# The up-projection of eight experts on two halves of the TensorE array, with the bias added in the gelu

**Profile.** The page is one execution under the profiler, slowest core; times in us unless marked ns, Lnnn a source line. Parts: engine busy times, 40 slices in busy tenths (PEclk is TensorE's granted clock), DMA queues, the critical chain, the costliest instruction groups (busy, mean ns, idle before and its releaser), DMA issues.

```text
span 160.6 us, 6929 instructions
## 1 busy us (share of the span) xinstructions
PE 143.7 (89%) x2930; PEld 125.2 (78%) x2930; DVE 120.3 (75%) x332; ACT 100.0 (62%) x294; POOL 20.2 (13%) x43
## 2 busy tenths in 40 slices
PE   6999978999945699999999999999776999999984
PEld 2728746565534599988999999999775989998883
DVE  0053999997886899999999999999945347754732
ACT  2306283855832999999999999999782032403310
POOL 7962603150000000000000000000001010100100
PEclk9999999999995569999999999999955579999999
DMA  5990000000000000000000000000000000000000
GB/s 159 367 273 22 0 0 6 0 6 0 0 4 0 0 4 4 4 4 4 0 0 4 0 0 0 0 4 4 4 2 0 4 0 8 4 8 0 12 8 4
DMA packets 2320, 3.71 MB, mean 23 GB/s; under 512 B 902, under 2 KB 1277, under 8 KB 2302
## 3 DMA queue, kind: packets, MB, share of 16 engines
q1 hardware_dynamic: 1808, 2.63, 5.6%
q10 hardware_dynamic: 494, 0.80, 1.5%
HBM read 3.30 MB, written 0.14 MB: 21 GB/s over the span
## 4 chain that ended last, share of the span: by engine, by line
PE 48%; DVE 38%; issue 6%; ACT 4%; POOL 1%; DVEq 0%; POOLq 0%
PE ps L1007 12%; DVE bd L260 8%; DVE qbd L260 8%; PE ps L1066 7%; PE ps L1090 6%; PE ps L948 4%; PE ps L1118 4%; DVE x L700 3%; DVE q L710 3%; PE ps L860 3%; DVE score L614 2%; PE ps L908 2%; ACT mixbd L515 2%; PE ps L840 2%; DVE hidm L802 1%
## 5 line engine op out<-in xcount | busy, mean ns | idle before, releaser
L409 ACT ACTIVATE bd<-x,cst 119x272 f16<-119x272 f16 (+1 forms) x63 | 30.5, 530 | 0.3 <-DVE x L694 0.2
L260 DVE TENSOR_TENSOR bd<-x,blocks 119x1360 f16<-119x1360 f16 (+1 forms) x35 | 29.6, 848 | 0.0
L1007 PE MATMUL ps<-q,qbd 119*128 119x34 f16 (+1 forms) x960 | 29.2, 178 | 0.2 <-issue 0.2
L1007 PE MATMUL ps<-x,bd 119*128 119x34 f16 (+1 forms) x960 | 28.1, 180 | 0.5 <-DVE bd L260 0.5
L1007 PEld LDWEIGHTS ps<-x,bd 119*128 119x128 f16 (+1 forms) x960 | 27.5, 97 | 1.0 <-DVE bd L260 0.9
L1007 PEld LDWEIGHTS ps<-q,qbd 119*128 119x128 f16 (+1 forms) x960 | 27.5, 96 | 0.3 <-issue 0.3
L409 ACT ACTIVATE qbd<-q,cst 119x272 f16<-119x272 f16 (+1 forms) x54 | 26.5, 536 | 0.1
L260 DVE TENSOR_TENSOR qbd<-q,blocks 119x1360 f16<-119x1360 f16 (+1 forms) x30 | 25.4, 846 | 0.0
L523 ACT ACTIVATE hid<-ps 128x476 f32<-128x476 f32 (+1 forms) x10 | 5.3, 534 | 21.5 <-PE ps L1090 21.3
L350 POOL TENSOR_TENSOR rstd<-powarg,exponent 119x1 f32<-119x1 f32 (+1 forms) x5 | 2.8, 552 | 113.5 <-DVE powarg L770 113.5
L992 PE MATMUL ps<-units,times 119*128 119x170 f16 (+1 forms) x60 | 14.3, 239 | 1.6 <-DVE x L694 1.5
(11 more groups left out here) (131 smaller groups left out, 246.5 us busy)
## 6 DMA issues: line engine op xcount, KB each, us to landing
x_sb<-x_l_dram SPq DMA_DIRECT2D x4, 357.0 KB, 6.3
p<-p_dram SPq DMA_DIRECT2D x2, 256.0 KB, 8.6
p<-p_dram ACTq DMA_DIRECT2D x1, 320.0 KB, 7.5
cst<-cst_dram ACTq DMA_DIRECT2D x1, 303.5 KB, 4.0
x_sb<-x_l_dram SPq DMA_DIRECT2D x1, 204.0 KB, 8.5
p<-p_dram SPq DMA_DIRECT2D x1, 192.0 KB, 2.6
p<-p_dram ACTq DMA_DIRECT2D x1, 130.5 KB, 5.6
out_dram<-res SPq DMA_DIRECT2D x4, 29.8 KB
```

The lines of the kernel that those rows point to most:

```text
L260: return engine_tt(dst[r, t, :, :, 0:n * ROWS].rearrange("p s h (g c) -> p (s h) g c", c=ROWS), src[r, t].rearrange("p s h c -> p (s h) c" ...
L409: last = nc.scalar.activation(dst[r, t, :, :, ROWS * g:ROWS * g + ROWS].rearrange("p s h c -> p (s h) c"), src[r, t].rearrange("p s h c -> ...
L1007: last = mm(out, spread_parts[r, t, i, k, :], parts[r, t, :, k, :], start=False, stop=(k == HEADS - 1 and i + j == 2))
```

**Timings so far.**

| | before |
|---|---|
| median of 3 runs | 161.41 us (160.76 to 161.99) |
| profiled execution, its own time | 162.51 us |
| profiled execution, span | 160.6 us |
| PE busy | 143.7 us (89%) |
| PE weight loads busy | 125.2 us (78%) |
| DVE busy | 120.3 us (75%) |
| ACT busy | 100.0 us (62%) |
| mean granted TensorE clock | 0.926 |

**Computes.**

```python
gate_scores = x @ Wg + bg                      # x: layernorm of h2, (512, 64)
_, idx = jax.lax.top_k(gate_scores, K)         # K = 2 of E = 8 experts
mask = jax.nn.one_hot(idx, E).sum(axis=-2)
h = jax.nn.gelu(jnp.einsum('td,edh->teh', xf, W1) + b1[None], approximate=False)   # 8 x (64 -> 128)
y = jnp.einsum('teh,ehd->ted', h, W2) + b2[None]
out = jnp.einsum('ted,te->td', y, mf)
```

**Modification.** The weights of experts 4-7 are loaded to partitions 64 to 127, so that experts 0-3 use array rows 0-63 and experts 4-7 rows 64-127; the eight matmuls are issued in turn, low and high, ahead of the transpose of the picks. The normalised tokens are written twice side by side, so that the transpose yields them on both halves, and ScalarE copies each half. The bias b1 is loaded by itself, transposed once before the iterations, and added by ScalarE in the gelu, which becomes one instruction for each expert instead of one for four.

```diff
-            sp.dma_start(p65[0:D, col65["w1"][0]:], p65_in[0:D, col65["w1"][0]:]).then_inc(ffn_loaded, 16)
+            sp.dma_start(p65[0:D, lo:mid], p65_in[0:D, lo:mid]).then_inc(ffn_loaded, 16)
+            sp.dma_start(p65[D:2 * D, mid:hi], p65_in[0:D, mid:hi]).then_inc(ffn_loaded, 16)
+            sp.dma_start(b1[:, :], p65_in[D:D + 1, lo:hi].rearrange("o (e h) -> (o e) h", h=HIDDEN)).then_inc(b1_loaded, 16)
...
+            act.wait_ge(b1_done, 1)
+            nc.scalar.copy(b1T[:, :], bank(B_IDLE, HIDDEN, EXPERTS)).then_inc(b1T_ready, 1)
...
-                nc.scalar.activation(hid[:, t % 2, 4 * half:4 * half + 4, 0:R[t]],
-                                     bank(B_UP + half, HIDDEN, 4 * R[t]).rearrange("p (e n) -> p e n", e=4),
-                                     ACT.Gelu).then_inc(hid_ready, 1)
+                for k in range(4):
+                    e = 4 * half + k
+                    last = nc.scalar.activation(hid[:, t % 2, e, 0:R[t]],
+                                                ps[:, B_UP + half, k * R[t]:(k + 1) * R[t]],
+                                                ACT.Gelu, bias=b1T[:, e:e + 1])
+                last.then_inc(hid_ready, 1)
...
                 nc.scalar.copy(zT[0:D, t, 0:R[t]], bank(B_MISC, D, R[t])).then_inc(zT_ready, 1)
+                nc.scalar.copy(zT2[D:, t, 0:R[t]], ps[D:, B_MISC, 0:R[t]]).then_inc(zT_ready, 1)
...
-                ts(zn[r, t, :], h2[r, t, :], moments[r, t, 0:1], rstd[r, t, 0:1], ALU.subtract, ALU.mult
+                ts(zn[r, t], h2[r, t, None, :].broadcast_to([R[t], 2, D]), moments[r, t, 0:1], rstd[r, t, 0:1], ALU.subtract, ALU.mult
...
-                pe.wait_ge(zT_ready, t + 1)
+                pe.wait_ge(zT_ready, 2 * (t + 1))
...
-            def up(t, half):
+            def up(t):
                 if t >= 1:
-                    pe.wait_ge(hid_ready, 2 * (t - 1) + half + 1)
+                    pe.wait_ge(hid_ready, 2 * t)
                 for k in range(4):
-                    last = mm(ps[:, B_UP + half, k * R[t]:(k + 1) * R[t]], w1[:, 4 * half + k, :],
-                              zT[:, t, 0:R[t]], start=True, stop=True)
-                last.then_inc(up_done, 1)
+                    low = mm(ps[:, B_UP, k * R[t]:(k + 1) * R[t]], w1[0:D, k, :], zT[0:D, t, 0:R[t]],
+                             start=True, stop=True)
+                    high = mm(ps[:, B_UP + 1, k * R[t]:(k + 1) * R[t]], w1[D:, 4 + k, :], zT2[D:, t, 0:R[t]],
+                              start=True, stop=True)
+                low.then_inc(up_done, 1)
+                high.then_inc(up_done, 1)
...
-                    up(s - 2, 0)
+                    up(s - 2)
                     turn_picks(s - 2)
-                    up(s - 2, 1)
                     picks(s - 2)
```

More of the change, by code:

```diff
@@ L167, in vit_layer @@
         farr = sb("farr", [128, 4, RMAX], BF16)
-        zn = sb("zn", [RMAX, TILES, D])
+        zn = sb("zn", [RMAX, TILES, 2, D])
         zT = sb("zT", [128, TILES, RMAX])
+        zT2 = sb("zT2", [128, TILES, RMAX])
+        b1 = sb("b1", [EXPERTS, HIDDEN])
+        b1T = sb("b1T", [HIDDEN, EXPERTS])
         gate = sb("gate", [RMAX, EXPERTS])
@@ L202, in vit_layer @@
         p119_loaded, cst_loaded, ffn_loaded = sem("p119_loaded"), sem("cst_loaded"), sem("ffn_loaded")
-        bias_loaded, tokb_loaded = sem("bias_loaded"), sem("tokb_loaded")
+        bias_loaded, tokb_loaded, b1_loaded, b1_done = (sem(n) for n in (
+            "bias_loaded", "tokb_loaded", "b1_loaded", "b1_done"))
         stored = sem("stored")
@@ L237, in vit_layer @@
         cols_ready, gram_read, at_ready = sem("cols_ready"), sem("gram_read"), sem("at_ready")
-        zT_ready, hid_ready = sem("zT_ready"), sem("hid_ready")
+        zT_ready, hid_ready, b1T_ready = sem("zT_ready"), sem("hid_ready"), sem("b1T_ready")
         pool_setup, rstd_ready, rstd2_ready, base_ready, base_step = (sem(n) for n in (
@@ L270, in vit_layer @@
         block = ctx.enter_context(nc.Block())
-        fills = [("exponent", exponent[:], -0.5), ("xnT", xnT[:], 0.0), ("p65", p65[D:, :], 0.0),
+        fills = [("exponent", exponent[:], -0.5), ("xnT", xnT[:], 0.0), ("p65", p65[D:, 0:col65["w1"][0]], 0.0),
                  ("wvo", wvo[D:, :], 0.0), ("units", units[:, :, 0, :], 0.0), ("units", units[:, :, HEADS + 1, :], 0.0), ("kT", kT[:], 0.0),
@@ L290, in _ @@
             sp.dma_start(p119[:, D:], p119_in[:, D:]).then_inc(p119_loaded, 16)
-            sp.dma_start(p65[0:D, col65["w1"][0]:], p65_in[0:D, col65["w1"][0]:]).then_inc(ffn_loaded, 16)
+            lo, hi = col65["w1"]
+            mid = (lo + hi) // 2
+            sp.dma_start(p65[0:D, lo:mid], p65_in[0:D, lo:mid]).then_inc(ffn_loaded, 16)
+            sp.dma_start(p65[D:2 * D, mid:hi], p65_in[0:D, mid:hi]).then_inc(ffn_loaded, 16)
+            sp.dma_start(b1[:, :], p65_in[D:D + 1, lo:hi].rearrange("o (e h) -> (o e) h", h=HIDDEN)).then_inc(b1_loaded, 16)
             sp.dma_start(p128[:, col128["w2"][0]:], p128_in[:, col128["w2"][0]:]).then_inc(ffn_loaded, 16)
             sp.wait_ge(pool_setup, filled("p65"))
-            bias_row = slice(col65["wg"][0], n65)
+            bias_row = slice(*col65["wg"])
             sp.dma_start(p65[D:D + 1, bias_row], p65_in[D:D + 1, bias_row]).then_inc(bias_loaded, 16)
@@ L522, in gelu @@
                     act.wait_ge(hidm_ready, 2 * (t - 1))
-                nc.scalar.activation(hid[:, t % 2, 4 * half:4 * half + 4, 0:R[t]],
-                                     bank(B_UP + half, HIDDEN, 4 * R[t]).rearrange("p (e n) -> p e n", e=4),
-                                     ACT.Gelu).then_inc(hid_ready, 1)
+                if t == 0 and half == 0:
+                    act.wait_ge(b1T_ready, 1)
+                for k in range(4):
[4 more added lines that the diff above has]
+                last.then_inc(hid_ready, 1)
             def pick_out(t):
@@ L969, in _ @@
                     project(s)
+            pe.wait_ge(b1_loaded, 16)
+            pe.wait_ge(at_ready, TILES - 1)
+            nc.tensor.transpose(bank(B_IDLE, HIDDEN, EXPERTS), b1[:, :], ident[0:EXPERTS, 0:EXPERTS]).then_inc(b1_done, 1)
             pe.wait_ge(peak_ready, 1)
@@ L1073, in turn_z @@
                     pe.wait_ge(pickT_ready, 2 * t)
-                nc.tensor.transpose(bank(B_MISC, D, R[t]), zn[0:R[t], t, :], ident[0:R[t], 0:R[t]]
-                                    ).then_inc(zt_done, 1)
+                nc.tensor.transpose(bank(B_MISC, 2 * D, R[t]), zn[0:R[t], t].rearrange("p s d -> p (s d)"),
+                                    ident[0:R[t], 0:R[t]]).then_inc(zt_done, 1)
             def gates(t):
@@ L1079, in gates @@
                     pe.wait_ge(bias_loaded, 32)
-                    pe.wait_ge(ffn_loaded, 32)
+                    pe.wait_ge(ffn_loaded, 48)
                     pe.wait_ge(pool_setup, filled("zT"))
-                pe.wait_ge(zT_ready, t + 1)
+                pe.wait_ge(zT_ready, 2 * (t + 1))
                 mm(bank(B_MISC, R[t], EXPERTS), zT[:, t, 0:R[t]], wg, start=True, stop=True
                    ).then_inc(gate_done, 1)
-            def up(t, half):
+            def up(t):
                 if t >= 1:
-                    pe.wait_ge(hid_ready, 2 * (t - 1) + half + 1)
+                    pe.wait_ge(hid_ready, 2 * t)
                 for k in range(4):
-                    last = mm(ps[:, B_UP + half, k * R[t]:(k + 1) * R[t]], w1[:, 4 * half + k, :],
-                              zT[:, t, 0:R[t]], start=True, stop=True)
-                last.then_inc(up_done, 1)
+                    low = mm(ps[:, B_UP, k * R[t]:(k + 1) * R[t]], w1[0:D, k, :], zT[0:D, t, 0:R[t]],
[4 more added lines that the diff above has]
+                high.then_inc(up_done, 1)
             def turn_picks(t):
```

**After the run.**

| | before | after |
|---|---|---|
| median (lowest to highest) | 161.61 us (160.76 to 161.99) | 179.16 us (178.89 to 181.55) |
| runs | 4 | 4 |
| profiled execution, span | 160.6 us | 177.6 us |
| mean granted TensorE clock | 0.926 | 0.801 |
| PE busy | 143.7 us | 155.5 us |

What follows compares the result with a forecast made beforehand. TensorE's fixed order set the end before; ScalarE was then to end each full tile's waits. Four tiles losing 2.4 us, plus the second token copy, less the last tile's 0.6, gave about +2.2: 163.6 us, range 160.2 to 167.0.

Steps and rivals of the forecast that it cites:

- the longer chain through ScalarE: In each full tile, four gelus, the picks' copy and four more gelus on ScalarE end the waits, costing about 0.6 us.
- the sum over the tiles: Four full tiles lose 2.4 us, the second token copy adds, the last tile gives back: together about +2.2 us.
- 0.94 us for the up-projection: All eight experts of a full tile take about 0.94 us if both array halves work at the same time.
- 0.94 for half of the down-projection: The second half of a full tile's down-projection, last work term in its forecast chain, takes 0.94 us.
- The two halves of the array do work at once: In the up-projection, both array halves working together would take 0.9 us of TensorE time off each full tile.
- ScalarE then ends the wait for the picks: After the up-projection, ScalarE runs gelus 0-3, the picks' copy (0.23 us), then gelus 4-7, and ends the waits.
- four gelus: Four single-expert gelus on ScalarE take 1.1 to 1.35 us instead of 0.57 for the wide one.
- The forecast chain of a full tile: From the end of attention through up-projection, gelus, picks' copy, hidm product and half the down-projection: 5.4 us, before 4.77.
- The second copy of the tokens: Adds about 0.2 us in each of the two steps whose gates waited for the first copy.
- The last tile: Gives back about 0.6 us, because choosing experts covers its up-projection and first gelus.
- That the halves don't overlap: Rival in the up-projection: the first gelu waits for all 1.83 us, time about 167 us; no separate chance given.
- That short gelus hide behind other work: Rival: gelus follow at 0.2 us or less, ScalarE hides again, time near 159 us; no separate chance given.

**Why the prediction was wrong.**

The main cause of the 17.6 us is TensorE's clock. It falls to 1.2 GHz near 117 us in both kernels: before, at 116.8 us, while TensorE waited between the pseudo-inverse and the attention; after, at 117.1 us, 0.7 us into the attention behind that wait. In the kernel before it came back to 2.4 GHz at 130.5 us, in the second half of the first up-projection; in the changed kernel it never came back. The prediction said 163.6 us with a range of 160.2 to 167.0. Its direction was right, but mostly for another reason: the longer chain through ScalarE that it summed up is the smaller part of the loss, about 3.6 us by the run told below. Its range lacked the way that was taken.

**The step that failed** is the sum over the tiles, "a full tile loses about 0.6 us, four lose 2.4". Its terms, 0.94 us for the up-projection and 0.94 for half of the down-projection, were read at the full clock, and the sum took it for granted that the changed kernel would get that clock back where the old one did. The page's row of the granted clock stood ahead of it, at half from 117 to 130 us. The question to ask was what TensorE did when the clock rose, because the change replaces just that work. With the clock left at half, attention and the down-projection of a full tile took 3.29 us each; at the full clock they took 1.71 and about 1.88.

**That it is the clock** is shown by adding work. Eight matmuls per tile, put into the changed kernel where TensorE waits, brought the clock back at 132.4 us and the time from 179.16 to 164.87 us. These 14.3 us are what the clock cost by not coming back; the added matmuls' own time comes on top.

**Which part of the change keeps it low** is shown by each part alone. Half rows alone (experts 0-3 on rows 0 to 63, experts 4-7 on rows 64 to 127, in the old order, with the old gelus, no overlap and the bias b1 left out) took 184.5 us, against 161.25 us for the kernel before: the clock stayed at half although TensorE was busy 10.00 of every 10 us from 130 to 170 us. One gelu per expert alone took 163.9 to 170.0 us, and the eight up-projections ahead of the picks' transpose alone (b1 left out again) took 163.5 to 167.5 us; with either the clock returned in every execution, sometimes later. With all eight up-projections on 128 rows again and both of these kept, four executions took 168.6 to 182.1 us, so the waits together also delay the rise: in the one of 181.4 us, to 168.7 us. The half rows suffice by themselves to keep the clock at half to the end; the waits only delay it. Full rows are no guarantee either: in that execution of 181.4 us TensorE worked without a gap from 144 to 156 us, with 128 rows in the up-projection, and the clock stayed at half. Why matmuls on half of the rows do not bring the clock back inside the chip, no run here shows. Nor do the runs tell whether the eight added matmuls brought it back by their kind (119 rows, 170 columns, float16) or because they fill the wait. The Trainium skill's page TensorE: Matmul & The Clock Gate (What's actually happening) speaks of how busy TensorE is; in the run of half rows alone it was busy for 40.00 of 40 us and the clock stayed at half, so here the measurement differs from that description, if busy is the busy time of the profile.

**What was right.** The two halves of the array do work at once: eight experts in 1.14 us at the full clock in the kernel with the eight matmuls added, 144.38 to 145.52, against 0.94 + 0.89 before and 0.94 forecast. ScalarE then ends the wait for the picks, as forecast: four gelus took 1.11 us where 1.1 to 1.35 were expected. The forecast chain of a full tile was 5.4 us and came out at 5.40 us in that kernel, against 4.77 before. That the totals agree so closely is in part luck: behind the picks' copy the chain went through their broadcast, one hidm product (the gelus' output times the picks) and the whole down-projection of 1.88 us, and not through the gelus of experts 4-7 and half of the down-projection. The 0.63 us per tile match the 0.6 of the sum, and that kernel's median, 164.87 us, lies 3.6 us above the kernel before; the sum had +2.2. The second copy of the tokens added 0.26 us to the two steps whose gates wait for it, near the 0.2 of the sum. The last tile gave back 0.16 us from the transpose of its picks to the end (3.01 us before, 2.85 there) and not 0.6, with 0.59 us of the added matmuls in that chain; the picks' copy ended 0.2 us before they did (158.52 and 158.73 us), so without them it would have been about 0.4 us at most, an estimate from these two ends.

**The rivals.** That the halves don't overlap (167 us) was not the case. That short gelus hide behind other work (159 us) was not the case either: in the changed kernel TensorE waited 4.9 us in all for the picks' copy behind them. Neither had a clock that stays low.

**What to carry to other kernels.**

Where a profile shows the clock at half and then rising, look up which matmuls ran when it rose, before these are made shorter, smaller or moved: the rows of what follows were read at the clock that came back there. Here packing took eight small matmuls from 1.83 to 1.14 us at the full clock, but with the clock left at half the attention and the down-projection behind them went from 1.71 and 1.88 to 3.29 us each. Where such a stretch has to stay, a few matmuls on full rows in a wait that is there anyway are a cheap test of whether the clock is the loss. Where they stand may matter: in the changed kernel eight per tile in the wait for the picks' copy brought the clock back in all four executions, while twenty ahead of the first gates did not in the execution that was profiled.

**What the runs showed of the hardware that was not expected.**

TensorE busy 10.00 of 10.00 us for 40 us on end, with 64-row up-projections among its matmuls, was granted 1.2 GHz throughout, in the kernel before with nothing of the change but the half rows and without b1. In the same kernel, attention matmuls of 119 rows and 64 columns and down-projections of 128 rows and 64 columns ran between them, 3.29 us each, and the clock did not rise in those either. Nor is it full rows alone that raise it: with the up-projection on 128 rows again and the rest of the change kept, one execution had 12 us of TensorE without a gap (144 to 156 us) at half the clock.

How long the clock stayed low could differ between executions of one kernel by ten microseconds and more: in that kernel one of four came to 168.6 us with a mean granted clock of 0.906, and the others to 179.4 to 182.1 us with 0.808 to 0.836.

The clock could also fall while TensorE worked: with only the eight up-projections, on 128 rows, put ahead of the picks' transpose it rose at 131.8 us and fell again at 135.2 us, 0.4 us into the attention.
